# A post-norm decoder layer on one core: cross attention with its weights multiplied in pairs beforehand

## The chip, the cores and the metric

The kernel runs on one core of one Trainium2 chip. The metric is the device time of one execution in microseconds. PE is TensorE, DVE is VectorE, ACT is ScalarE, POOL is GpSimd, and SP is the engine whose queue issues nearly all DMAs.

## The reference, cut to what matters

Input `x` is (16, 256, 512), the context `ctx` likewise. Three sub-layers follow each other, each with a residual and a layer norm: causal self attention, cross attention to the context, and a routed mixture of eight experts. The change is in cross attention, where one 32 x 32 matrix serves all 16 heads:

```
q = x1.reshape(n, L, 16, 32) @ Wq.T      # per head, one Wq (32 x 32) for all heads
k = ctx.reshape(n, L, 16, 32) @ Wk.T
v = ctx.reshape(n, L, 16, 32) @ Wv.T
energy = where(mask == 0, -1e20, q . k)   # (heads, 256, 256)
out = softmax(energy / sqrt(512)) @ v     # heads side by side: (256, 512)
x2 = layernorm(x1 + out @ Wo.T + bo)
```

So q.k is x1_head (Wq^T Wk) ctx_head, and out @ Wo.T is (softmax @ ctx_head) (Wv^T Wo_head^T): both pairs of matrices can be multiplied before any token is read.

## The kernel before, in words

Two phases follow each other. The attention phase (up to about 1450 us of the span) does all of both attentions and the router's logits. The expert phase behind it selects tokens and runs the experts, and is not touched.

**The attention phase** is one software pipeline, an order written out by hand for each engine. Iteration i has a self slot (self attention of batch row i) and a cross slot (cross attention of row i - 1), each of 16 heads. Iterations run from -1 to 17; 3 to 14 are a hardware loop, the rest is unrolled. `parts(i)` says what an iteration holds. In a slot, PE does at step p: the scores of head p + 2 (L403, with the mask L400 or the causal part L407), in one step of four the transposed sums (L446), the transposes of head p's probabilities (L420), one "fill" if the step has one, and in one step of four the weighted values of the last four heads (L437). PE waits at L420 for ACT's exponential of head p (L730). That one waits for DVE's row maxima (L591, L594, L595). DVE's and ACT's steps run through the same p in a fixed order, so a fill's evacuation stands in one line with the row maxima and exponentials.

**The fills** are the other matrix work, through two PSUM banks used in turn (`FILLS`). In the self slot: kx0, kx1 (p 0, 1; the cross keys, `head_projection`, six matmuls L475 each from the split context `xt`); x1t0, x1t1 (p 2, 3; transposes of x1, L466, evacuated into `xt` as a high and a low part); qx0, qx1 (p 5, 6; the cross queries, L475 again, from `xt` into `qp`); wox0, wox1 (p 7, 8; the cross output projection, L459, 128x512 fp32); vx0, vx1 (p 9, 10; the cross values, four fp32 matmuls L514 each, shown as eight in the trace); x2t0, x2t1 and the router's logits (p 13 to 15). In the cross slot: yt0, yt1 (p 0, 1), the self projections q0, q1, k0, k1 (p 4 to 7, L486), wo0, wo1 (p 9, 10), v0, v1 (p 12, 14, L549).

**A "split" fill** is evacuated twice: ACT copies the high part (L749), DVE subtracts it from the PSUM bank for the low part (L628) and frees the bank.

**The stacks.** Queries and keys are brought into the layout of the scores by SP's queue: `stack` issues 32 DMAs of 128 KB per slot (L334), for cross attention first 16 for the keys, then 16 for the queries, and waits before each half for the low parts of its fills. PE's first scores of a slot wait for all 32.

**Sharing of tiles.** `xt` holds in turn the split context, x1 transposed, and the split input of the self projections; POOL writes the last (L894, L896) and the split context (L907, L909), and holds for qx1's matmuls to be done before it overwrites `xt`. `bdraw` holds the three 128 x 128 block-diagonal copies of Wq^T, Wk^T, Wv^T, and from iteration 2 on the logits.

**The start** loads the weights, splits them (L714 to L721 on ACT, L580 and L584 on DVE), and then iteration -1 has only the fills of the first row's self attention.

The lines that a sentence can't say:

```
for p in range(H):                          # PE, one slot
    if at(i, kind, p + 2): scores(*at(i, kind, p + 2))
    if p % HG == 2 and at(i, kind, p - 3): spread_sums(j, k, h // HG)
    if at(i, kind, p): transpose_probs(i, kind, p)
    filler(i, p)
    if p % HG == 0 and at(i, kind, p - 1): weigh(j, k, h // HG)
```

Of the kernel before, what the change touches and what calls it, by code (L numbers as in the profile page):

```python
# [59 lines left out]
def parts(i):  # L60
# [12 lines left out]
    ("qx0", "prep", "split"), ("qx1", "prep", "split"),  # L73
# [75 lines left out]
def attention_phase(nc, io, x2_dram, acc_dram, logit_dram):  # L149
    ctx = ExitStack()  # L150
    with ctx:
# [3 lines left out]
        def sem(name):  # L155
            return ctx.enter_context(nc.semaphore(name))
# [7 lines left out]
        bdq = [sb(f"bdq_{p}", [P, P], F32R) for p in ("hi", "lo")]  # L164
        bdk = [sb(f"bdk_{p}", [P, P], F32R) for p in ("hi", "lo")]
# [50 lines left out]
        wscaled = sem("wscaled")  # L216
        pool_zero = sem("pool_zero")
# [40 lines left out]
                for t in (xln, x1, x1res, x2)]  # L258

# [49 lines left out]
        def _(sp):  # L309
# [17 lines left out]
            def stack(kind, i, b):  # L327
                q, k = (qp, qs[kind], (0, 1, 0, 1)), (kp, ks[kind], (0, 0, 1, 1))
                for (src, dst, order), last in ((q, "q1"), (k, "k1")) if kind == "self" else ((k, "kx1"), (q, "qx1")):
# [55 lines left out]
        def _(pe):  # L385
            pe.wait_ge(consts_pool, 4)
            pe.wait_ge(wsplit, 6)
# [102 lines left out]

            def fill_first(i, p):
                have = parts(i)
                if p in (0, 1) and have["prep"]:
                    if p == 0:
                        pe.wait_ge(ctx_split, i)
                    head_projection(i, f"kx{p}", bdk, p)
# [4 lines left out]
                if p in (5, 6) and have["prep"]:  # L501
                    was_emptied(pe, i, f"x1t{p - 5}")
                    head_projection(i, f"qx{p - 5}", bdq, p - 5)
# [4 lines left out]
                if p in (9, 10) and have["prep"]:  # L508
                    t = p - 9
                    if t == 0:  # L510
                        pe.wait_ge(ld_ctx, i * 16)
                    ps, is_full = fill_bank(i, f"vx{t}")
                    for c in range(C):
                        last = nc.tensor.matmul(ps[:, c * P:(c + 1) * P], ctxt[:, c, t * P:(t + 1) * P], bdraw[:, 2, :],  # L514
                                                start=c == 0, stop=True, skip_group_check=True)
                    last.then_inc(is_full, 1)
# [13 lines left out]
            def fill_second(i, p):  # L530
# [14 lines left out]
                if p in (12, 14) and have["qkv"]:  # L545
                    t = (p - 12) // 2
                    ps, is_full = fill_bank(i, f"v{t}")
                    for c in range(C):
                        last = nc.tensor.matmul(ps[:, :], xtf[:, c, t * P:(t + 1) * P], wv[:, c, :],  # L549
                                                start=c == 0, stop=c == C - 1)  # L550
                    last.then_inc(is_full, 1)

# [22 lines left out]
        def _(dve):  # L575
# [6 lines left out]
            for n, bd in enumerate((bdq, bdk)):  # L582
                dve.wait_ge(wsplit_hi, 5 + n)
                nc.vector.tensor_tensor(bd[1][:], bdraw[:, n, :], bd[0][:].bitcast(F32), ALU.subtract).then_inc(wsplit, 1)  # L584
# [49 lines left out]
            def fill_first(i, p):  # L634
# [9 lines left out]
                if p in (6, 7) and have["prep"]:  # L644
                    low_pair(i, "qx", p - 6, qp)
# [24 lines left out]
            def fill_second(i, p):  # L670
                have = parts(i)
                if 5 <= p < 9 and have["qkv"]:
                    low_pair(i, "qk"[(p - 5) // 2], (p - 5) % 2, (qp, kp)[(p - 5) // 2])
                if p in (10, 11) and have["wo"]:
# [34 lines left out]
        def _(act):  # L709
# [7 lines left out]
            act.wait_ge(ld_w, 16 * (7 + 3 * HG))  # L717
            nc.scalar.mul(bdraw[:, 0, :], bdraw[:, 0, :], float(D) ** -0.5).then_inc(wscaled, 1)
            act.wait_ge(wscaled, 3)
            nc.scalar.copy(bdq[0][:], bdraw[:, 0, :]).then_inc(wsplit_hi, 1)  # L720
            nc.scalar.copy(bdk[0][:], bdraw[:, 1, :]).then_inc(wsplit_hi, 1)  # L721
# [39 lines left out]
            def fill_first(i, p):  # L761
# [9 lines left out]
                if p in (6, 7) and have["prep"]:  # L771
                    high_part(i, f"qx{p - 6}", pair(qp[0], p - 6))
# [9 lines left out]
            def fill_second(i, p):  # L782
# [22 lines left out]
                if 5 <= p < 9:  # L805
# [5 lines left out]
                    high_part(i, f"{name}{k}", pair(d[0], k))  # L811
                if p in (13, 15):
# [24 lines left out]
        def _(pool):  # L837
# [28 lines left out]
            def body(i):  # L866
# [23 lines left out]
                if have["qkv"]:  # L890
                    filled(pool, i, "qx1")
# [9 lines left out]
                if have["wo"]:  # L901
# [4 lines left out]
                    filled(pool, i, "qx1")  # L906
# [683 lines left out]
```

## Time and profile before

| | us |
|---|---|
| median of 3 runs | 2329.36 (2326.74 to 2329.88) |
| the profiled execution, its own time | 2323.3 |
| its span, first to last instruction | 2321.6 |
| busy: PE / PEld / DVE / ACT / POOL | 2054.3 / 1551.1 / 1269.6 / 1093.5 / 376.0 |

The profiled execution's own time is its span and 1.7 us around it. Busy PE is a modelled figure, since matmuls are pipelined: a row's duration holds the tail of the pipeline, and what a matmul costs in a dense row of them is the distance from one start to the next.

### The profile page before, as it was taken

What the parts mean: (1) busy time and instruction counts of PE and PEld (TensorE: products, weight loads), DVE (VectorE), ACT (ScalarE), POOL (GpSimd) and SP (SyncE); (2) the same over time, 40 slices, a digit from 0 to 9 for tenths busy, and PEclk for the clock granted to TensorE, in tenths of its full rate; (3) what the DMA queues carried; (4) which work ended last, traced back from release to release, by engine and by line L of the source; (5) the groups of instructions that cost most, each with busy time, mean ns of one, the idle gap of its engine ahead of it and who ended that gap; (6) DMA issues with size and microseconds to landing.
All of it is one profiled execution on the core that took longest, in us unless ns stands there. A gap on an engine that the chain in (4) does not pass through costs nothing. (4 is left out here: it accounts for less than half of the span.)

```text
span 2321.6 us, 42991 instructions
## 1 busy us (share of the span) xinstructions
PE 2054.3 (88%) x13618; PEld 1551.1 (67%) x13618; DVE 1269.6 (55%) x2823; ACT 1093.5 (47%) x3109; POOL 376.0 (16%) x476
## 2 busy tenths in 40 slices
PE   3779999999999999999999986159999999999996
PEld 2556766766676776676676654048788787887884
DVE  1355566566566556656656664663534445444466
ACT  2345565565565556556556543023444444434442
POOL 1111121211111112112121110010110101101033
PEclk9889999999999999999999998569999999999998
DMA  5364655546456356455554632222324424243274
GB/s 156 80 148 104 149 140 126 142 122 149 118 135 170 98 146 157 109 146 134 131 136 122 144 87 68 80 81 101 114 76 137 140 90 131 86 137 112 90 245 176
DMA packets 202250, 291.00 MB, mean 125 GB/s; under 512 B 22088, under 2 KB 159688, under 8 KB 193608
## 3 DMA queue, kind: packets, MB, share of 16 engines
q1 hardware_dynamic: 194952, 272.32, 42.9%
q0 software_dynamic: 7232, 17.83, 2.9%
q8 instruction: 37, 0.61, 0.1%
q14 instruction: 29, 0.24, 0.0%
HBM read 122.16 MB, written 33.69 MB: 67 GB/s over the span
## 5 line engine op out<-in xcount | busy, mean ns | idle before, releaser
L730 ACT ACTIVATE pr<-scores,nmax 128x256 f32<-128x256 f32 (+1 forms) x1024 | 450.9, 454 | 133.6 <-DVE nmax L591 66.8
L420 PE MATMUL probsT<-ident,pr 128*128 128x128 f32 x1792 | 290.2, 279 | 74.2 <-ACT pr L730 72.5
L603 DVE COPY pt<-probsT 128x512 f32<-128x512 f32 (+1 forms) x320 | 201.8, 631 | 185.1 <-PE outT L437 169.9
L1451 ACT ACTIVATE h<-h,b1t 128x512 f32<-128x512 f32 x128 | 88.0, 687 | 401.6 <-PE h L1198 396.3
L1338 DVE TENSOR_TENSOR h_lo<-h,h_hi 128x512 fp32r<-128x512 f32 x128 | 88.7, 693 | 329.1 <-ACT h_hi L1455 329.1
L420 PEld LDWEIGHTS probsT<-ident,pr 128*128 128x128 f32 x1792 | 198.4, 141 | 105.1 <-ACT pr L730 77.7
L730 ACT ACTIVATION_READ_ACCUMULATOR pr<-scores,nmax 128x1 f32 x1024 | 214.9, 210 | 0.0
L591 DVE TENSOR_REDUCE nmax<-scores 128x2 f32<-128x512 f32 x256 | 174.2, 681 | 72.6 <-PE scores L403 72.3
L1168 PE MATMUL y<-w_hi,h_hi 128*128 128x512 f32 x512 | 205.8, 402 | 0.9 <-DVE h_lo L1338 0.3
L1198 PE MATMUL h<-fxt_hi,w_hi 128*128 128x512 f32 x512 | 199.9, 391 | 1.5 <-DVE fxt_lo L1327 1.5
L1168 PE MATMUL y<-w_hi,h_lo 128*128 128x512 f32 x512 | 199.8, 390 | 0.0
L1168 PE MATMUL y<-w_lo,h_hi 128*128 128x512 f32 x512 | 199.6, 390 | 0.0
L1198 PE MATMUL h<-fxt_lo,w_hi 128*128 128x512 f32 x512 | 199.3, 389 | 0.0
L1198 PE MATMUL h<-fxt_hi,w_lo 128*128 128x512 f32 x512 | 199.2, 389 | 0.0
L862 POOL COPY rspread<-rinv 128x256 f32<-128x256 f32 x128 | 53.2, 416 | 885.6 <-DVE rinv L607 885.6
L403 PE MATMUL scores<-ks_self,qs_self 128*128 128x256 f32 x512 | 131.0, 337 | 27.6 <-DMA ks_self<-kp_lo 27.3
L403 PE MATMUL scores<-ks_cross,qs_cross 128*128 128x256 f32 x512 | 152.2, 379 | 0.0
L739 ACT COPY pt<-probsT 128x384 f32<-128x384 f32 (+1 forms) x192 | 100.3, 522 | 79.7 <-PE probsT L420 79.5
L403 PEld LDWEIGHTS scores<-ks_self,qs_self 128*128 128x128 f32 x512 | 80.0, 191 | 61.3 <-issue 29.3
L549 PE MATMUL fill<-wv,xtf 128*128 128x512 f32 x256 | 119.6, 611 | 0.0
L745 ACT COPY rsb<-outT 128x256 f32<-128x256 f32 x128 | 47.9, 374 | 152.1 <-PE outT L446 151.6
L1496 POOL DMA_INDIRECT xin<-x_rows,nidx x32 | 42.8, 1336 | 462.7 <-DVE nrv L1306 455.4
(222 smaller groups left out, 4462.5 us busy)
## 6 DMA issues: line engine op xcount, KB each, us to landing
w1raw<-in_w SPq DMA_DIRECT2D x32, 1024.0 KB, 6.4
w2raw<-in_w SPq DMA_DIRECT2D x32, 1024.0 KB, 4.8
qs_self<-qp_hi SPq DMA_DIRECT2D x128, 128.0 KB, 2.5
qs_self<-qp_lo SPq DMA_DIRECT2D x128, 128.0 KB, 2.6
ks_self<-kp_hi SPq DMA_DIRECT2D x128, 128.0 KB, 2.7
ks_self<-kp_lo SPq DMA_DIRECT2D x128, 128.0 KB, 3.0
ks_cross<-kp_hi SPq DMA_DIRECT2D x128, 128.0 KB, 2.6
ks_cross<-kp_lo SPq DMA_DIRECT2D x128, 128.0 KB, 2.8
```

Of the source, the lines that this page charges most:

```text
L403: last = nc.tensor.matmul(s[:, t * T:(t + 1) * T], qs[kind][:, h, t * P:(t + 1) * P], ks[kind][:, h, :], start=kind == "self" and t == 0, ...
L420: last = nc.tensor.transpose(ptp[h % 2][:, col:col + P], pr[h % 2][:, t * T + k * P:t * T + (k + 1) * P], ident[:])
L549: last = nc.tensor.matmul(ps[:, :], xtf[:, c, t * P:(t + 1) * P], wv[:, c, :], start=c == 0, stop=c == C - 1)
L591: last = nc.vector.tensor_reduce(nmax[:, h, :], s[:, :].rearrange("p (t k) -> p t k", t=TT), AX.X, ALU.max, negate=True)
L603: nc.vector.tensor_copy(pt[h % HG][:, 0:w], ptp[h % 2][:, 0:w]).then_inc(copied[h % 2], 1)
L730: last = nc.scalar.activation(pr[h % 2][:, t * T:t * T + w], score_bank(kind, h)[:, t * T:t * T + w], ACT.Exp, bias=nmax[:, h, t:t + 1], a ...
L739: nc.scalar.copy(pt[h % HG][:, 0:w], ptp[1][:, 0:w]).then_inc(copied[1], 1)
L862: nc.gpsimd.tensor_copy(rspread[:, :, :].rearrange("p t (h d) -> p (t h) d", d=HD), rinv[:, g, :, :].rearrange("p t h -> p (t h)").unsquee ...
L1168: last = nc.tensor.matmul(yp[s][:, :], hp[k][a][:, s * P:(s + 1) * P], w2[g % 2][x][:, m, :], start=f == 0 and n == 0, stop=f == FC - 1 an ...
L1198: last = nc.tensor.matmul(hps[k][:, :], w1[g % 2][a][:, c, m * P:(m + 1) * P], xt[x][:, c, :], start=c == 0 and n == 0, stop=c == C - 1 an ...
L1338: nc.vector.tensor_tensor(hp[f % 2][1][:], h[:, :], hp[f % 2][0][:].bitcast(F32), ALU.subtract).then_inc(h_split, 1)
L1451: nc.scalar.activation(h[:, :], hps[f % 2][:, :], ACT.Gelu_apprx_tanh, bias=b1t[:, e, f:f + 1]).then_inc(gelu, 1)
```

## The change

`Wq^T`, `Wk^T` and `Wv^T` are turned on PE in iteration -1 (`fuse_cross`, cross slot, p 9), through PSUM and ACT into `bdturn`. One matmul makes the fused query and key matrix (ACT scales it and splits it, DVE takes its low part at p 12), and four 128x512 matmuls multiply the value matrix into `wox`. PE waits at p 13 of iteration -1 for ACT's copies.

In every iteration from 1 to 16 the key fills kx0, kx1 use the fused matrix `bdqk`. The fills qx0, qx1 are gone on PE, ACT and DVE. The query half of the cross stack reads `xt` (x1 transposed, high and low) where it read `qp`, and waits for the low parts of x1t0, x1t1. POOL therefore waits for the cross stack to have landed, where it waited for qx1, before it overwrites `xt`. The value fills vx0, vx1 are four transposes each, with the identity, where they were four fp32 matmuls. At the start, PE waits for four low parts of weights where it waited for six, and ACT and DVE no longer split `bdq`, `bdk`.

The diff (the four new semaphores' lines are left out):

```
--- before.py
+++ after.py
@@ -70,7 +70,6 @@
 FILLS = [(n, p, k % 2, how) for k, (n, p, how) in enumerate([
     ("kx0", "prep", "split"), ("kx1", "prep", "split"),
     ("x1t0", "prep", "split"), ("x1t1", "prep", "split"),
-    ("qx0", "prep", "split"), ("qx1", "prep", "split"),
     ("wox0", "post", "sum"), ("wox1", "post", "sum"),
     ("vx0", "prep", "whole"), ("vx1", "prep", "whole"),
     ("x2t0", "post", "whole"), ("x2t1", "post", "whole"),
@@ -161,8 +160,7 @@
         wv = sb("wv", [P, C, D])
         wo = {"self": sb("wo", [P, C, D]), "cross": sb("wox", [P, C, D])}
         bdraw = sb("bdraw", [P, 3, P])
-        bdq = [sb(f"bdq_{p}", [P, P], F32R) for p in ("hi", "lo")]
-        bdk = [sb(f"bdk_{p}", [P, P], F32R) for p in ("hi", "lo")]
+        bdqk = [sb(f"bdqk_{p}", [P, P], F32R) for p in ("hi", "lo")]
         ws = sb("ws", [P, C, E])
         lnwb = sb("lnwb", [P, 2, C])
         bo = sb("bo", [P, D])
...
@@ -256,6 +258,8 @@
 
         raws = [t[:, :, :].rearrange("p t d -> p (t d)").rearrange("p (c n) -> p c n", c=C)
                 for t in (xln, x1, x1res, x2)]
+        bdturn = x2[:, 0, 0:3 * P].rearrange("p (n e) -> p n e", n=3)
+        fused_wox = [scp[2], ptp[0], ptp[1], orp]
 
         def steps(eng, body):
 
@@ -325,8 +329,9 @@
             sp.wait_ge(wsplit, 4)
 
             def stack(kind, i, b):
-                q, k = (qp, qs[kind], (0, 1, 0, 1)), (kp, ks[kind], (0, 0, 1, 1))
-                for (src, dst, order), last in ((q, "q1"), (k, "k1")) if kind == "self" else ((k, "kx1"), (q, "qx1")):
+                q = (qp if kind == "self" else xt, qs[kind], (0, 1, 0, 1))
+                k = (kp, ks[kind], (0, 0, 1, 1))
+                for (src, dst, order), last in ((q, "q1"), (k, "k1")) if kind == "self" else ((k, "kx1"), (q, "x1t1")):
                     was_emptied(sp, i, last[:-1] + "0")
                     was_emptied(sp, i, last)
                     for j, part in enumerate(order):
@@ -384,7 +389,7 @@
         @block.tensor
         def _(pe):
             pe.wait_ge(consts_pool, 4)
-            pe.wait_ge(wsplit, 6)
+            pe.wait_ge(wsplit, 4)
             pe.wait_ge(ld_w, 16 * (7 + 3 * HG))
 
             def scores(i, kind, h):
@@ -488,19 +493,29 @@
                                                     skip_group_check=True)
                 last.then_inc(is_full, 1)
 
+            def fuse_cross():
+
+                for n in range(3):
+                    last = nc.tensor.transpose(scp[0][:, n * P:(n + 1) * P], bdraw[:, n, :], ident[:])
+                last.then_inc(turned, 1)
+                pe.wait_ge(turned_sb, 1)
+                nc.tensor.matmul(scp[1][:, 0:P], bdturn[:, 1, :], bdturn[:, 0, :], start=True, stop=True).then_inc(fused, 1)
+                for c in range(C):
+                    nc.tensor.matmul(fused_wox[c][:, :], bdturn[:, 2, :], wo["cross"][:, c, :], start=True,
+                                     stop=True).then_inc(fused, 1)
+
             def fill_first(i, p):
                 have = parts(i)
+                if p == 0 and isinstance(i, int) and i == 1:
+                    pe.wait_ge(wsplit, 5)
                 if p in (0, 1) and have["prep"]:
                     if p == 0:
                         pe.wait_ge(ctx_split, i)
-                    head_projection(i, f"kx{p}", bdk, p)
+                    head_projection(i, f"kx{p}", bdqk, p)
                 if p in (2, 3) and have["prep"]:
                     if p == 2:
                         pe.wait_ge(done["x1"], i * TT)
                     transpose_chunks(i, f"x1t{p - 2}", x1, p - 2)
-                if p in (5, 6) and have["prep"]:
-                    was_emptied(pe, i, f"x1t{p - 5}")
-                    head_projection(i, f"qx{p - 5}", bdq, p - 5)
                 if p in (7, 8) and have["post"]:
                     if p == 7:
                         pe.wait_ge(normed, heads_before(i, "self", HG))
@@ -511,8 +526,7 @@
                         pe.wait_ge(ld_ctx, i * 16)
                     ps, is_full = fill_bank(i, f"vx{t}")
                     for c in range(C):
-                        last = nc.tensor.matmul(ps[:, c * P:(c + 1) * P], ctxt[:, c, t * P:(t + 1) * P], bdraw[:, 2, :],
-                                                start=c == 0, stop=True, skip_group_check=True)
+                        last = nc.tensor.transpose(ps[:, c * P:(c + 1) * P], ctxt[:, c, t * P:(t + 1) * P], ident[:])
                     last.then_inc(is_full, 1)
                 if p in (13, 14) and have["post"]:
                     if p == 13:
@@ -549,6 +563,10 @@
                         last = nc.tensor.matmul(ps[:, :], xtf[:, c, t * P:(t + 1) * P], wv[:, c, :],
                                                 start=c == 0, stop=c == C - 1)
                     last.then_inc(is_full, 1)
+                if p == 9 and isinstance(i, int) and i == FIRST:
+                    fuse_cross()
+                if p == 13 and isinstance(i, int) and i == FIRST:
+                    pe.wait_ge(fused_sb, 1 + C)
 
             def slot(i, kind, filler):
                 for p in range(H):
@@ -579,9 +597,6 @@
                 w, k = (wq, wk)[n // 2], n % 2
                 nc.vector.tensor_tensor(w[1][:, :, k * T:(k + 1) * T], raws[n], w[0][:, :, k * T:(k + 1) * T].bitcast(F32),
                                         ALU.subtract).then_inc(wsplit, 1)
-            for n, bd in enumerate((bdq, bdk)):
-                dve.wait_ge(wsplit_hi, 5 + n)
-                nc.vector.tensor_tensor(bd[1][:], bdraw[:, n, :], bd[0][:].bitcast(F32), ALU.subtract).then_inc(wsplit, 1)
 
             def row_max(i, kind, h):
 
@@ -641,8 +656,6 @@
                     if p == 4:
                         dve.wait_ge(ld_x, 16 * (i + 2))
                     ln_stats("y", xln, i + 1, p - 4)
-                if p in (6, 7) and have["prep"]:
-                    low_pair(i, "qx", p - 6, qp)
                 if p in (8, 9) and have["post"]:
                     t = p - 8
                     if t == 0:
@@ -671,6 +684,9 @@
                 have = parts(i)
                 if 5 <= p < 9 and have["qkv"]:
                     low_pair(i, "qk"[(p - 5) // 2], (p - 5) % 2, (qp, kp)[(p - 5) // 2])
+                if p == 12 and isinstance(i, int) and i == FIRST:
+                    dve.wait_ge(wsplit_hi, 5)
+                    nc.vector.tensor_tensor(bdqk[1][:], bdraw[:, 0, :], bdqk[0][:].bitcast(F32), ALU.subtract).then_inc(wsplit, 1)
                 if p in (10, 11) and have["wo"]:
                     t = p - 10
                     if t == 0:
@@ -714,11 +730,19 @@
                     nc.scalar.mul(raws[n], raws[n], float(HD) ** -0.5).then_inc(wscaled, 1)
                     act.wait_ge(wscaled, n + 1)
                 nc.scalar.copy(w[0][:, :, k * T:(k + 1) * T], raws[n]).then_inc(wsplit_hi, 1)
-            act.wait_ge(ld_w, 16 * (7 + 3 * HG))
-            nc.scalar.mul(bdraw[:, 0, :], bdraw[:, 0, :], float(D) ** -0.5).then_inc(wscaled, 1)
-            act.wait_ge(wscaled, 3)
-            nc.scalar.copy(bdq[0][:], bdraw[:, 0, :]).then_inc(wsplit_hi, 1)
-            nc.scalar.copy(bdk[0][:], bdraw[:, 1, :]).then_inc(wsplit_hi, 1)
+
+            def fuse_cross():
+
+                act.wait_ge(wsplit, 4)
+                act.wait_ge(turned, 1)
+                nc.scalar.copy(bdturn, scp[0][:, 0:3 * P].rearrange("p (n e) -> p n e", n=3)).then_inc(turned_sb, 1)
+                act.wait_ge(fused, 1)
+                nc.scalar.mul(bdraw[:, 0, :], scp[1][:, 0:P], float(D) ** -0.5).then_inc(fused_sb, 1)
+                for c in range(C):
+                    act.wait_ge(fused, 2 + c)
+                    nc.scalar.copy(wo["cross"][:, c, :], fused_wox[c][:, :]).then_inc(fused_sb, 1)
+                act.wait_ge(fused_sb, 1)
+                nc.scalar.copy(bdqk[0][:], bdraw[:, 0, :]).then_inc(wsplit_hi, 1)
 
             def exponentiate(i, kind, h):
 
@@ -768,8 +792,6 @@
                     if p == 3:
                         filled(act, i, "kx1")
                     high_part(i, f"x1t{p - 3}", pair(xt[0], p - 3))
-                if p in (6, 7) and have["prep"]:
-                    high_part(i, f"qx{p - 6}", pair(qp[0], p - 6))
                 if p in (10, 11) and have["prep"]:
                     if p == 10:
                         wait(act, weighted, heads_before(i, "self", HG))
@@ -809,6 +831,8 @@
                     if p == 5 and not have["prep"] and i >= 0:
                         act.wait_ge(stacked["self"], (i + 1) * 2 * HG * HG * 16)
                     high_part(i, f"{name}{k}", pair(d[0], k))
+                if p == 9 and isinstance(i, int) and i == FIRST:
+                    fuse_cross()
                 if p in (13, 15):
                     t = (p - 13) // 2
                     if t == 0 and have["self"]:
@@ -888,7 +912,8 @@
                     widen(i, "self", 2)
                     widen(i, "self", 3)
                 if have["qkv"]:
-                    filled(pool, i, "qx1")
+                    if have["prep"]:
+                        hold(pool, stacked["cross"], i * 2 * HG * HG * 16)
                     for k in range(2):
                         was_emptied(pool, i, f"yt{k}")
                         nc.gpsimd.tensor_copy(xt[0][:, 2 * k:2 * k + 2, :], xtf[:, 2 * k:2 * k + 2, :]).then_inc(y_high, 1)
@@ -903,7 +928,8 @@
 
                     hold(pool, ld_ctx, 16 * (i + 1))
                     filled(pool, i, "k1")
-                    filled(pool, i, "qx1")
+                    if have["prep"] and not have["qkv"]:
+                        hold(pool, stacked["cross"], i * 2 * HG * HG * 16)
                     nc.gpsimd.tensor_copy(xt[0][:, :, :], ctxt[:, :, :]).then_inc(ctx_high, 1)
                     hold(pool, ctx_high, i + 1)
                     nc.gpsimd.tensor_tensor(xt[1][:, :, :], ctxt[:, :, :], xt[0][:, :, :].bitcast(F32),
```

## Rows read from the trace of the kernel before

**Rows 1.** The page, busy time of each engine over the span.
```profile
PE 2054.3 (88%) x13618; PEld 1551.1 (67%) x13618; DVE 1269.6 (55%) x2823; ACT 1093.5 (47%) x3109; POOL 376.0 (16%) x476
```

**Rows 2.** Windows: us; busy PE, PEld, DVE, ACT, POOL; PEclk; DMA.
```profile
643.54:650.28 6.74, 6.08 (x58) 4.89 (x59) 6.53 (x21) 5.37 (x20) 0.85 (x3) 1.00 0.69 158
651.66:660.10 8.44, 8.44 (x41) 3.92 (x39) 4.00 (x11) 3.04 (x14) 0.40 (x1) 1.00 0.87 195
640.14:723.56 83.42, 78.88 (x587) 57.38 (x585) 51.25 (x119) 47.55 (x170) 15.64 (x22) 1.00 0.55 135
```

**Rows 3.** Timeline, PE, self slot of one loop iteration, heads 5 to 8.
```profile
647.38 0.37 PE L475 MATMUL fill<-xt_hi,bdq_hi 128*128 128x256 f32 x1
...
648.18 0.40 PE L403 MATMUL scores<-ks_self,qs_self 128*128 128x256 f32 x2
...
649.25 0.54 PE L420 MATMUL probsT<-ident,pr 128*128 128x128 f32 x3 [0.32 <-ACT pr L730]
...
651.27 0.55 PE L420 MATMUL probsT<-ident,pr 128*128 128x128 f32 x3 [0.41 <-ACT pr L730]
651.66 3.60 PE L459 MATMUL fill<-wox,ot_cross 128*128 128x512 f32 x8
```

**Rows 4.** Timeline of DVE, then of ACT, in the same stretch.
```profile
647.75 0.41 DVE L595 TENSOR_REDUCE nmax<-scores 128x1 f32<-128x256 f32 x1
...
649.86 0.41 DVE L595 TENSOR_REDUCE nmax<-scores 128x1 f32<-128x256 f32 x1
650.28 0.69 DVE L628 TENSOR_TENSOR qp_lo<-fill,qp_hi 128x512 fp32r<-128x512 f32 x1
...
648.20 0.37 ACT L730 ACTIVATE pr<-scores,nmax 128x128 f32<-128x128 f32 x1 [1.18 <-DVE nmax L595]
...
650.30 0.37 ACT L730 ACTIVATE pr<-scores,nmax 128x128 f32<-128x128 f32 x1
```

**Rows 5.** Timeline, PE: a fill of four transposes, then the value fill.
```profile
642.10 0.60 PE L466 MATMUL fill<-ident,x 128*128 128x128 f32 x4
642.45 0.48 PE L403 MATMUL scores<-ks_self,qs_self 128*128 128x256 f32 x2
...
660.91 1.06 PE L514 MATMUL fill<-bdraw,ctxt 128*128 128x128 f32 x8
661.72 0.48 PE L403 MATMUL scores<-ks_self,qs_self 128*128 128x256 f32 x2
```

**Rows 6.** Timeline of DVE, then ACT, behind the value fills.
```profile
663.85 0.41 DVE L595 TENSOR_REDUCE nmax<-scores 128x1 f32<-128x256 f32 x1
...
664.60 0.41 ACT L730 ACTIVATE pr<-scores,nmax 128x128 f32<-128x128 f32 x1
...
667.20 0.37 ACT L730 ACTIVATE pr<-scores,nmax 128x128 f32<-128x128 f32 x1 [0.46 <-DVE nmax L595]
```

**Rows 7.** Timeline of SP's queue and PE; then the DMA issues.
```profile
662.11 2.54 SPq L334 DMA_DIRECT2D qs_cross<-qp_lo  x4
...
668.18 0.38 PE L400 MATMUL scores<-maskb,identb 128*128 128x512 bf16 x1
...
qs_cross<-qp_lo SPq DMA_DIRECT2D x128, 128.0 KB, 3.0
```

**Rows 8.** Timeline of the start: DVE, then PE.
```profile
22.32 0.29 DVE L584 TENSOR_TENSOR bdq_lo<-bdraw,bdq_hi 128x128 fp32r<-128x128 f32 x1 [3.64 <-ACT bdq_hi L720]
...
22.73 0.68 DVE L616 BATCH_NORM_STATS2 stats_y<-xln 128x6 f32<-128x512 f32 x1
...
65.24 0.79 PE L403 MATMUL scores<-ks_self,qs_self 128*128 128x256 f32 x2 [15.86 <-DMA ks_self<-kp_lo]
```

**Rows 9.** Windows as in Rows 2: a sparse stretch, another, what followed it.
```profile
677.90:681.10 3.20, 1.79 (x14) 1.45 (x13) 2.27 (x6) 3.20 (x13) 1.88 (x2) 1.00 0.00 0
1370.70:1374.10 3.40, 1.63 (x10) 1.19 (x10) 3.40 (x4) 1.10 (x5) 1.82 (x1) 1.00 0.00 0
1374.20:1377.50 3.30, 3.07 (x21) 1.89 (x22) 1.00 (x4) 0.00 (x0) 0.40 (x1) 0.50 0.16 45
```

More of the change, by code:

```diff
@@ L163, in attention_phase @@
         bdraw = sb("bdraw", [P, 3, P])
-        bdq = [sb(f"bdq_{p}", [P, P], F32R) for p in ("hi", "lo")]
-        bdk = [sb(f"bdk_{p}", [P, P], F32R) for p in ("hi", "lo")]
+        bdqk = [sb(f"bdqk_{p}", [P, P], F32R) for p in ("hi", "lo")]
         ws = sb("ws", [P, C, E])
@@ L216, in attention_phase @@
         wscaled = sem("wscaled")
+        turned = sem("turned")
+        turned_sb = sem("turned_sb")
+        fused = sem("fused")
+        fused_sb = sem("fused_sb")
         pool_zero = sem("pool_zero")
@@ L327, in stack @@
             def stack(kind, i, b):
-                q, k = (qp, qs[kind], (0, 1, 0, 1)), (kp, ks[kind], (0, 0, 1, 1))
-                for (src, dst, order), last in ((q, "q1"), (k, "k1")) if kind == "self" else ((k, "kx1"), (q, "qx1")):
+                q = (qp if kind == "self" else xt, qs[kind], (0, 1, 0, 1))
+                k = (kp, ks[kind], (0, 0, 1, 1))
+                for (src, dst, order), last in ((q, "q1"), (k, "k1")) if kind == "self" else ((k, "kx1"), (q, "x1t1")):
                     was_emptied(sp, i, last[:-1] + "0")
@@ L489, in projection, with fuse_cross @@
                 last.then_inc(is_full, 1)
+            def fuse_cross():
+                for n in range(3):
+                    last = nc.tensor.transpose(scp[0][:, n * P:(n + 1) * P], bdraw[:, n, :], ident[:])
+                last.then_inc(turned, 1)
+                pe.wait_ge(turned_sb, 1)
+                nc.tensor.matmul(scp[1][:, 0:P], bdturn[:, 1, :], bdturn[:, 0, :], start=True, stop=True).then_inc(fused, 1)
+                for c in range(C):
+                    nc.tensor.matmul(fused_wox[c][:, :], bdturn[:, 2, :], wo["cross"][:, c, :], start=True,
+                                     stop=True).then_inc(fused, 1)
             def fill_first(i, p):
                 have = parts(i)
+                if p == 0 and isinstance(i, int) and i == 1:
+                    pe.wait_ge(wsplit, 5)
                 if p in (0, 1) and have["prep"]:
@@ L513, in fill_first @@
                     for c in range(C):
-                        last = nc.tensor.matmul(ps[:, c * P:(c + 1) * P], ctxt[:, c, t * P:(t + 1) * P], bdraw[:, 2, :],
-                                                start=c == 0, stop=True, skip_group_check=True)
+                        last = nc.tensor.transpose(ps[:, c * P:(c + 1) * P], ctxt[:, c, t * P:(t + 1) * P], ident[:])
                     last.then_inc(is_full, 1)
@@ L551, in fill_second @@
                     last.then_inc(is_full, 1)
+                if p == 9 and isinstance(i, int) and i == FIRST:
+                    fuse_cross()
+                if p == 13 and isinstance(i, int) and i == FIRST:
+                    pe.wait_ge(fused_sb, 1 + C)
             def slot(i, kind, filler):
@@ L673, in fill_second @@
                     low_pair(i, "qk"[(p - 5) // 2], (p - 5) % 2, (qp, kp)[(p - 5) // 2])
+                if p == 12 and isinstance(i, int) and i == FIRST:
+                    dve.wait_ge(wsplit_hi, 5)
+                    nc.vector.tensor_tensor(bdqk[1][:], bdraw[:, 0, :], bdqk[0][:].bitcast(F32), ALU.subtract).then_inc(wsplit, 1)
                 if p in (10, 11) and have["wo"]:
@@ L716, in _, with fuse_cross @@
                 nc.scalar.copy(w[0][:, :, k * T:(k + 1) * T], raws[n]).then_inc(wsplit_hi, 1)
[L717 to L721, printed above, removed]
+            def fuse_cross():
+                act.wait_ge(wsplit, 4)
+                act.wait_ge(turned, 1)
+                nc.scalar.copy(bdturn, scp[0][:, 0:3 * P].rearrange("p (n e) -> p n e", n=3)).then_inc(turned_sb, 1)
+                act.wait_ge(fused, 1)
+                nc.scalar.mul(bdraw[:, 0, :], scp[1][:, 0:P], float(D) ** -0.5).then_inc(fused_sb, 1)
+                for c in range(C):
+                    act.wait_ge(fused, 2 + c)
+                    nc.scalar.copy(wo["cross"][:, c, :], fused_wox[c][:, :]).then_inc(fused_sb, 1)
+                act.wait_ge(fused_sb, 1)
+                nc.scalar.copy(bdqk[0][:], bdraw[:, 0, :]).then_inc(wsplit_hi, 1)
             def exponentiate(i, kind, h):
@@ L811, in fill_second @@
                     high_part(i, f"{name}{k}", pair(d[0], k))
+                if p == 9 and isinstance(i, int) and i == FIRST:
+                    fuse_cross()
                 if p in (13, 15):
@@ L890, in body @@
                 if have["qkv"]:
-                    filled(pool, i, "qx1")
+                    if have["prep"]:
+                        hold(pool, stacked["cross"], i * 2 * HG * HG * 16)
                     for k in range(2):
@@ L905, in body @@
                     filled(pool, i, "k1")
-                    filled(pool, i, "qx1")
+                    if have["prep"] and not have["qkv"]:
+                        hold(pool, stacked["cross"], i * 2 * HG * HG * 16)
                     nc.gpsimd.tensor_copy(xt[0][:, :, :], ctxt[:, :, :]).then_inc(ctx_high, 1)
```

17 lines of the change are left out of this document (4 added, 13 removed).

## The prediction

> **What bounds the kernel now.** The page first [rows 1]: PE is busy for 88% of the span, the others for 55% and less. Then one loop iteration by stretches [rows 2]: 78.88 of 83.42 us have PE busy, which reads like a kernel bound by PE everywhere. It isn't. In the wox fills (651.66 to 660.10) PE is busy throughout and nobody else is; just before, from 643.54 to 650.28, DVE is busy for 6.53 of 6.74 us, the rest being the few tenths between dependent instructions. So the iteration has stretches with different limits, and the question is in which of them the removed work lies. The timelines of one iteration answer it; all twelve of the loop have the same order.
>
> Qx0 and qx1 lie at heads 5 and 6 of the self slot. PE does qx0 from 647.38 to 648.18 and still waits before the transposes of head 6 (649.25) and of head 7 (651.27), each time for ACT's exponential [rows 3]. ACT waits for DVE: head 6's exponential starts at 648.20, behind 1.18 us of idle, when its row maximum (647.75 + 0.41) is there; head 7's starts at 650.30, right behind 649.86 + 0.41 = 650.27 [rows 4]. DVE works without a wait up to there [rows 2], and no instruction of it ahead of 650.28 belongs to qx: the first qp_lo is the next one behind that row maximum [rows 4]. So what sets 651.66, the start of wox, is DVE's chain, and the change leaves it as it is.
>
> **The change, part by part.**
> *Query fills off PE.* Six matmuls in 0.80 us [rows 3], 1.6 us per iteration, 26 us over 16 iterations. All of it lies in front of waits that end when they did. Gain on the path: 0. Cover: DVE's chain of [rows 2, 4].
> *Query evacuations.* Two of 0.69 us off DVE [rows 4], two casts off ACT. DVE's first lies behind head 7's maximum, both beside the wox fills, where DVE is busy for 4.00 and ACT for 3.04 of 8.44 us [rows 2]. Gain 0.
> *Value fills.* A fill of four transposes takes 642.45 - 642.10 = 0.35 us, four fp32 matmuls 661.72 - 660.91 = 0.81 us [rows 5]: 0.46 us less, twice, at heads 9 and 10, where PE sets the pace. What is late next? Head 12's exponential starts at 664.60; its row maximum ends at 663.85 + 0.41 = 664.26 in an unbroken DVE sequence that starts with the weighting behind wox [rows 6]. So it can start at 664.30 and no earlier: 0.30 of 0.92 us is left. Head 14's exponential is held by DVE altogether (0.46 us of idle ahead of 667.20 [rows 6]), but PE runs later than it there, so 0.30 passes on to head 15, the logits and the cross slot, which hang on PE. Bounds: 0 (DVE eats all) and 0.92 us. I take 0.30. It counts in 14 iterations (in 1 and 16 PE stands before the first cross scores and waits for the stack): -4.2 us.
> *The stack.* Keys go first and SP's queue issues without a pause, so queries read from xt earlier change nothing: the last four issues start at 662.11 and are 2.54 us long, the last of them about 664.05, plus 3.0 us to landing: 667.05. PE comes at 668.18 [rows 7]. 1.1 us of slack; 0.30 fits, more than 1.1 would not.
> *POOL's new wait* for the stack's landing (667.05) stands ahead of its copies for the cross slot's yt fills, whose transposes come behind the logits. Queued behind it are those copies and later sums only. Cost 0.
> *The start.* PE, ACT and DVE get the fused products in iteration -1: three transposes, a matmul, four 512-column matmuls, five ACT copies, perhaps 6 us. PE idles for 15.86 us there until 65.24, for the self stack [rows 8], which covers it; without that cover it would cost the 6 us. DVE's two splits from 22.32 to 22.73 are gone [rows 8]: -0.4 if x has landed by then, 0 if not; I take -0.3.
> Sum of work and waits: -4.5 us.
>
> **The clock.** The change leaves PE with little to do where it waits. Today 647.38 to 651.66 is filled by twelve query matmuls. Without them PE issues head 8's scores at about 647.4 and the sums' transposes, is idle until 649.25, does transposes and scores until about 650.2, and is idle until 651.27. From 648.0 to 651.3 that is about 1.3 us of busy time in the profile's sense, an estimate from the durations in [rows 3]: head 6's transposes and head 9's scores 1.0 together, the rest tails. The trace has one stretch like this with work scattered in it: 1.63 us busy of 3.40 at a granted clock of 1.00, and the next 3.30 us at 0.50, 1.2 GHz; a stretch with 1.79 of 3.20, which comes in each iteration, kept 2.4 GHz [rows 9]. The new stretch is sparser than the one behind which the clock fell. What stands behind it is wox, bound by PE: 3.3 us at half rate, most of it on wox, cost about 1.6 us. Bounds: 0 (the clock holds) and 14 times 1.6 = 22.4 us. The stretch behind which it fell is a single case, and in the trace low stretches come where PE's work is thin, not behind each thin place, so I take half: 7 times 1.6 = +11.2 us.
> The Trainium skill (TensorE: Matmul & The Clock Gate, The HAM clock gate) puts it as the slow clock being the default and activity what releases it; by that, taking work from a waiting PE is not free.
>
> **Sum:** 2323.3 (the profiled execution, 6.1 below the median) - 4.5 + 11.2 = 2330.0. Against the median, 2329.4 + 6.7, I forecast 2336 us. The case's own range: 3 to 14 falls, -4.5 + 4.8 = +0.3 to +17.9 us, 2330 to 2347.
>
> **Rivals.**
> *The clock holds.* For: throughout the loop the clock is 1.00 today, through the sparse place of [rows 9] too; against: that place is busier. Then -4.5 us, 2325. It passes into the forecast where three falls eat the gain.
> *PE's removed work counts.* If my reading of the DVE chain is wrong (say DVE's sequence moves up with PE), heads 5 and 6 become shorter by up to 1.6 us and the value fills by 0.9. For: PE is busy 88% [rows 1]; against: [rows 4]. It would be capped by the stack, which lands 1.1 us ahead of PE [rows 7]: a new wait at the first cross scores. 14 x 1.1 = 15 us: 2314.
> The Trainium skill (Perfetto Trace Analysis, Identifying the Most-Contended Engine) says to work on the engine with the highest occupancy, for TensorE judged by its weight loads; with 67% against 55% [rows 1] that is still PE, and by that rule the whole 2.5 us x 14 = 35 us would come off, 2294. The trace of the stretch disagrees, and the stack's landing forbids it.
> *The change saves nothing and disturbs nothing:* the 0.30 is lost in DVE's order too: 2329.
>
> **How the numbers follow.** Clock falls: 0.5. Clock holds, -4.5: 0.32. Removed work counts: 0.1. Nothing moves: 0.08. A difference under 0.2% (4.7 us) can't be told from none here. Of the first case about 0.4 of 0.5 lies above +4.7 or close under it; I give slower 0.42. The second case sits on the lower bound, so half of its 0.32 goes to faster, with the third case's 0.1 and a little of the first: 0.28. The rest, 0.30, is within. The range for 8 in 10 takes in the clock holding and most of the falls: 2319 to 2344.
>
> **What would show it.** Each step in the changed kernel's loop: (1) wox starts as late behind the first key fill as before, with idle ahead of heads 6 and 7's transposes grown from 0.3 and 0.4 to over 1 us, released by ACT, and that by DVE's maxima; (2) vx fills of 0.35 us, and the exponential of head 12 right behind its maximum; (3) the first cross scores some 0.8 us behind the last landing; (4) granted clock 0.50 in stretches of about 3.4 us just behind heads 6 and 7 in some iterations, with wox matmuls half as fast. The prediction is wrong if the clock stays 1.00 in the loop (then 2325), or if wox starts earlier behind the slot's start (then the DVE chain was no bound).

## The result and the profile after

The changed kernel takes 2334.87 us (median; 2326.46 to 2339.04), the kernel before 2329.92 (2326.19 to 2332.44) beside it: a ratio of 1.0019, 95% interval 1.001 to 1.0028. It is slower by 0.19%, some 5 us; the forecast was 2336. The profiled execution took 2335.0 us with a span of 2333.3 and a mean granted clock of 0.955; the one before took 2323.3, 2321.6 and 0.964. That last one lies 6.6 us under the median of its kernel, while the changed kernel's lies at its median: the medians compare the kernels, and the two traces overstate the difference. The busy times fell on PE, PEld, DVE and ACT, to be held against [rows 1]:

```profile
PE 2038.2 (87%) x13311; PEld 1523.3 (65%) x13311; DVE 1248.4 (54%) x2790; ACT 1084.9 (46%) x3081; POOL 376.1 (16%) x476
```

So PE is busy for 16.1 us less by the page, and the span is 11.7 us longer. Where they went is seen first in the timeline of PE, changed kernel, the stretch of [rows 3]; the columns are the start, the duration, the engine, the line, the operation, and in brackets the idle time before it with its releaser:

```profile
640.37 0.37 PE L480 MATMUL fill<-xt_hi,bdqk_hi 128*128 128x256 f32 x1
...
651.85 0.54 PE L425 MATMUL probsT<-ident,pr 128*128 128x128 f32 x3 [1.03 <-ACT pr L754]
...
653.88 0.90 PE L425 MATMUL probsT<-ident,pr 128*128 128x128 f32 x3 [1.12 <-ACT pr L754]
654.57 4.77 PE L464 MATMUL fill<-wox,ot_cross 128*128 128x512 f32 x8
...
659.88 3.60 PE L464 MATMUL fill<-wox,ot_cross 128*128 128x512 f32 x8
...
665.00 0.60 PE L529 MATMUL fill<-ident,ctxt 128*128 128x128 f32 x4
665.35 0.48 PE L408 MATMUL scores<-ks_self,qs_self 128*128 128x256 f32 x2
...
672.03 0.38 PE L405 MATMUL scores<-maskb,identb 128*128 128x512 bf16 x1
```

The query fills are gone, and the waits ahead of head 6's and head 7's transposes have grown from 0.32 and 0.41 to 1.03 and 1.12 us. ACT's exponential still ends them, and DVE's row maximum ends ACT's wait, as in [rows 4]. ACT's two rows, then DVE's two:

```profile
650.81 0.37 ACT L754 ACTIVATE pr<-scores,nmax 128x128 f32<-128x128 f32 x1 [1.18 <-DVE nmax L610]
...
652.91 0.37 ACT L754 ACTIVATE pr<-scores,nmax 128x128 f32<-128x128 f32 x1 [0.54 <-DVE nmax L610]
```
```profile
650.36 0.42 DVE L610 TENSOR_REDUCE nmax<-scores 128x1 f32<-128x256 f32 x1
...
652.46 0.41 DVE L610 TENSOR_REDUCE nmax<-scores 128x1 f32<-128x256 f32 x1
```

Then the wox fill of eight matmuls is not 3.60 us long but 4.77, and its transposes ahead of it 0.90 instead of 0.55. The windows say why (columns as in Rows 2: length; busy PE, PEld, DVE, ACT, POOL; granted clock; DMA share; GB/s). The first three are this iteration, the last two the next one:

```profile
649.50:653.40 3.90, 2.23 (x19) 1.60 (x18) 3.69 (x13) 2.18 (x11) 0.89 (x2) 1.00 0.89 201
653.60:656.80 3.20, 2.92 (x6) 1.71 (x7) 2.15 (x7) 2.42 (x11) 0.40 (x1) 0.50 0.89 202
657.00:660.40 3.40, 3.40 (x15) 1.89 (x14) 1.02 (x3) 0.00 (x0) 0.00 (x0) 1.00 0.83 188
735.20:738.70 3.50, 1.61 (x15) 1.12 (x13) 3.40 (x12) 2.26 (x9) 0.89 (x2) 1.00 0.89 204
738.90:742.20 3.30, 3.23 (x6) 1.70 (x7) 1.94 (x6) 2.21 (x10) 0.40 (x1) 0.50 0.90 203
```

PE is busy for 2.23 of 3.90 us and for 1.61 of 3.50, and in the stretch behind each it has 1.2 GHz. In the loop this happens eight times, 3.4 us each, starting at 315.6, 400.9, 486.3, 653.5, 738.8, 824.2, 909.5 and 1244.0; in the trace of before the clock is full from 169.2 to 1374.2. This agrees with what the prediction took from the Trainium skill (TensorE: Matmul & The Clock Gate, The HAM clock gate): the work taken from a waiting PE was not free.

Cut at PE's first row of each kind in iterations 4 to 14, the traces give this table (us; worked out from the starts in the timelines, so 14.20 is 654.57 - 640.37 of the rows above). The last column counts the stretches at 0.50 in the loop, which is iterations 3 to 14. In iteration 3 the third time is longer in every kernel of the table (7.32 to 9.38), and is left out:

```
                                  kx0->wox0       wox0->vx0        vx0->first cross scores   falls
before                            13.86 to 13.89  9.25             7.30 to 7.31              0
after, no fall                    13.87 to 13.89  9.25 to 9.26     7.06 to 7.07
after, with a fall                13.88 to 14.20  10.42 to 10.95   7.06 to 7.07              8
after + spare matmuls, heads 5,6  13.88 to 13.89  9.25             7.06 to 7.07              0
before, value half alone          13.86 to 13.89  9.25             6.95                      0
before, statistics later          13.28 to 13.31  9.25             7.30                      1
after, statistics later           12.33 to 12.35  9.25 to 9.26     7.31 to 7.90              0
```

The one fall of the sixth row lies elsewhere: at the first cross scores of iteration 3, at 334.9, behind a single wait of 1.9 us.

From the kx0 of iteration 2 to that of iteration 15 (13 periods) the time went from 1088.3 to 1097.0 us: +8.7. Eight falls of about 1.65 are +13.2; 13 value steps of 0.24 are -3.1; what is left, -1.4, lies in the waits for the stacks, whose landings vary by some tenths from iteration to iteration. The remaining 3 us of +11.7 are -0.2 ahead of iteration 2 (q0 of the start at 32.06 instead of 32.89), +1.5 from the kx0 of iteration 15 to the load of the router's logits (1453.09 and 1463.16), and +1.6 behind it. The last two are not shown to come from the change. These stretches take 146.0 and 868.5 us in the trace of before, 147.5 and 870.1 in after, but also 149.0 and 870.2 in experiment 6, which is the kernel before with two statistics of DVE moved and nothing else. So a difference of this size comes without the change too.

### The profile page after: what moved, and what is told of

It is laid out like the page before. It is cut to its first block and busy times, and to the rows that moved or that the text cites. A ratio compares the mean times of both kernels' runs of the same rounds, so it can differ in the third digit from the quotient of the medians.

```text
span 2333.3 us, 42178 instructions
## 1 busy us (share of the span) xinstructions
PE 2038.2 (87%) x13311; PEld 1523.3 (65%) x13311; DVE 1248.4 (54%) x2790; ACT 1084.9 (46%) x3081; POOL 376.1 (16%) x476
## 5 line engine op out<-in xcount | busy, mean ns | idle before, releaser
L464 PE MATMUL fill<-wox,ot_cross 128*128 128x512 f32 x256 | 129.0, 653 | 1.3 <-DVE ot_cross L628 0.9
```

What stands on the lines that cost most here:

```text
L464: last = nc.tensor.matmul(ps[:, :], ot[kind][:, c, t * P:(t + 1) * P], w[:, c, :], start=c == 0, stop=c == C - 1)
```

## The experiments

"Spare" matmuls are matmuls whose result nothing reads.

**1. The clock, with PE's work put back.** After, plus six spare matmuls at each of heads 5 and 6: as much work as the query fills were, with no evacuation.

```
+                if p in (5, 6) and have["prep"]:
+                    was_emptied(pe, i, f"x1t{p - 5}")
+                    spare_work(f"x1t{p - 5}", p - 5)
```

> The changed kernel with the twelve removed query matmuls put back on PE alone at heads 5 and 6 of the self slot, into a PSUM bank that nobody reads (no evacuation, no use of the result: spare work only). Theory (the clock falls behind the sparse stretch and costs 1.7 us each time): no stretch at granted clock 0.50 inside the loop, value fills 9.25 us behind the start of wox in every iteration, first cross scores 7.06 us behind the value fills as in the changed kernel; time about 2326 to 2327 us, 3 to 4 below the kernel before (ratio 0.998 to 0.999) and 8 below the changed one. Rival (the slowdown is in POOL's or SP's new waits, or in the fused matrices): 2335 us as the changed kernel, or more for the added work.

2325.0 us, ratio 0.9989 (0.998 to 0.9998). No stretch of the loop is at 0.50. In the place of the first window above, 9.13 to 13.03 us behind kx0, PE is busy for 3.58 of 3.90 us instead of 2.23. The window that the prediction spoke of, 648.0 to 651.3, is this in the present kernel:

```profile
648.00:651.30 3.30, 2.58 (x22) 2.13 (x22) 3.20 (x11) 2.76 (x13) 0.88 (x2) 1.00 0.89 203
```

The table's row shows two things at once. Twelve matmuls more per iteration do not start wox any later, so on the path the query fills had cost nothing. And without the falls the change is a small gain: PE's lighter load at heads 5 and 6, and nothing else of the change, is what made it slower.

**2. The value half alone**, on the kernel before.

```
-                        last = nc.tensor.matmul(ps[:, c * P:(c + 1) * P], ctxt[:, c, t * P:(t + 1) * P], bdraw[:, 2, :],
-                                                start=c == 0, stop=True, skip_group_check=True)
+                        last = nc.tensor.transpose(ps[:, c * P:(c + 1) * P], ctxt[:, c, t * P:(t + 1) * P], ident[:])
```

> The kernel before with the value half of the change alone: the value and output matrices multiplied in iteration -1, vx0 and vx1 as transposes, query fills kept. Theory: 0.24 us per iteration from the value fills to the first cross scores, 14 iterations: 3.4 us less than the kernel before, ratio 0.9985, clock at 1.00 through the loop. Rival (transposes cool the clock too, or the saving was an accident of the phase): ratio 1.000 or above, stretches at 0.50.

2325.25 us, ratio 0.999 (0.9981 to 0.9999), no falls. The first cross scores come 0.35 us sooner behind vx0, but 13 periods together became only 1.6 us shorter. In iterations 4 to 14 the mean period fell by 0.21 (83.65 to 83.44). The other 0.13 were lost between the first self scores and the next kx0, 6.71 us apart here and 6.58 in before; why was not followed. Iteration 2 became 0.7 longer. The self stack is a bound in every iteration, with the first self scores 0.1 to 0.2 us behind its landing, but it does not take the gain: its first issue comes 10.3 us behind PE's first matmul of q0 in every kernel measured, and its landing 23.0 to 23.5 us behind that issue, so it moves with PE.

**3. The query half alone** (after, with the value fills as they were).

```
-                        last = nc.tensor.transpose(ps[:, c * P:(c + 1) * P], ctxt[:, c, t * P:(t + 1) * P], ident[:])
+                        last = nc.tensor.matmul(ps[:, c * P:(c + 1) * P], ctxt[:, c, t * P:(t + 1) * P], bdraw[:, 2, :],
+                                                start=c == 0, stop=True, skip_group_check=True)
```

> The changed kernel with the value half undone: vx0 and vx1 are fp32 matmuls with the block-diagonal value matrix again, no multiplied output matrix. Query fills stay removed. Theory: the falls of the clock come as in the changed kernel, some 5 to 11 in the loop at 1.7 us, and the 0.24 us per iteration is missing: ratio to the kernel before 1.003 to 1.006, some 2338 us. Rival (removed work counts by itself): ratio below 1.

2339.97 us, ratio 1.0042 (1.0024 to 1.006). The profiled execution, the slowest of its ten (2348.51 us), has eleven falls in the loop and one more in the same place of iteration 2; two of its windows:

```profile
745.70:748.90 3.20, 3.20 (x6) 1.68 (x7) 1.85 (x6) 2.13 (x9) 0.40 (x1) 0.50 0.90 204
831.00:834.20 3.20, 3.19 (x6) 1.71 (x7) 1.88 (x6) 2.15 (x9) 0.40 (x1) 0.50 0.90 204
```

With experiment 2 this splits the result: values 0.1% faster, queries 0.4% slower. Its runs spread over 19 us (2329.13 to 2348.51), those of experiment 1 over 6. The number of falls seems to differ from run to run. Only one execution is profiled, but the mean granted clock of each is on record: in this kernel it goes from 0.958 in the fastest to 0.951 in the slowest, in after from 0.960 (2326.46 us) to 0.952 (2339.04). The profiled executions of after, with eight falls, and of experiment 1, with none, have 0.955 and 0.961.

**4. The same spare work elsewhere**: twelve spare matmuls at the cross slot's head 2.

```
+                if p == 2 and have["qkv"] and have["prep"]:
+                    was_emptied(pe, i, "yt0")
+                    spare_work("yt0")
```

> The changed kernel with twelve spare matmuls of the same size (constant operands, result unread) at head 2 of the cross slot, where PE has 1.4 us of idle time ahead of head 3's transposes, and none at heads 5 and 6 of the self slot. Theory (the place counts): the clock still falls behind heads 6 and 7 of the self slot in about half of the iterations, ratio to the kernel before 1.001 to 1.004 as the changed kernel. Rival (the sum of PE's work over an iteration counts): no falls, ratio below 1.

2335.6 us, ratio 1.0032 (1.0022 to 1.0041); six falls in the loop stay, in the same place of the iteration. So it is the load just ahead of wox that counts, not PE's load per iteration.

**5. How little is enough**: six spare matmuls at head 6 alone.

```
+                if p == 6 and have["prep"]:
+                    was_emptied(pe, i, f"x1t{p - 5}")
+                    spare_work(f"x1t{p - 5}", p - 5)
```

> The changed kernel with six spare matmuls at head 6 alone, half of what the first experiment put back. Theory (it is the sparse stretch from head 6 to head 7 that counts): no fall in the loop, ratio 0.998 to 0.9995 as with twelve. Rival (all of the removed work is needed to hold the clock): some falls, ratio 1.000 to 1.002.

2324.88 us, ratio 0.9982 (0.997 to 0.9993), no falls in the loop. Half of the work is enough. The mean period of iterations 4 to 14 is 83.43 us for 83.65 in before: here about 0.22 of the 0.24 us of the value step reach the period.

**6 and 7. The chain that binds.** y's statistics (two of 0.68 us and their aggregates) stand in DVE's sequence at heads 4 and 5, ahead of the maxima that wox waits for. They are moved to heads 6 and 7, and their use from 7 to 8, first in the kernel before, then in after.

```
-                if p in (4, 5) and have["qkv"]:
-                    if p == 4:
+                if p in (6, 7) and have["qkv"]:
+                    if p == 6:
                         dve.wait_ge(ld_x, 16 * (i + 2))
-                    ln_stats("y", xln, i + 1, p - 4)
+                    ln_stats("y", xln, i + 1, p - 6)
+                if p == 8 and have["qkv"]:
+                    ln_apply("y", xln, i + 1)
...
-                if p == 7 and have["qkv"]:
-                    ln_apply("y", xln, i + 1)
```

In before:

> The kernel before with DVE's two statistics of the next row (L616, L618) moved from heads 4 and 5 to heads 6 and 7 of the self slot, and their use (L623) from head 7 to head 8; nothing else. Theory (DVE's chain sets the start of wox, and the query fills hide behind it): with 1.7 us less of DVE work ahead of head 7's maximum, what is late next is ACT's copy of qx0 ahead of head 7's exponential, so wox starts only 0.2 to 0.5 us earlier behind the first key fill (13.86 us before); ratio 0.997 to 0.999. Rival (DVE's chain is no bound): 13.86 as before, ratio 1.000 or above.

2323.78 us, ratio 0.9982 (0.9973 to 0.9992); wox starts 0.57 us sooner. In after:

> The same move in the changed kernel. Theory: the queries' removal now counts. Wox starts 1.2 to 1.5 us earlier behind the first key fill than the 13.88 us now; the landing of the cross stack caps what of it reaches the first cross scores at about 0.8 us per iteration (the slack of the changed kernel in iterations without a fall of the clock), a wait that shows as PE waiting for qs_cross. PE's idle time at heads 5 and 6 shrinks to below 1.5 us together, so few or no falls of the clock. Ratio to the kernel before 0.993 to 0.996, about 2316 us. Rival (removed query work never counts): 13.88 us and 1.001 as the changed kernel.

2314.57 us, ratio 0.9943 (0.9927 to 0.996), no fall in the loop. Wox starts 1.53 us sooner behind kx0. PE of this kernel in one iteration:

```profile
645.25 0.54 PE L425 MATMUL probsT<-ident,pr 128*128 128x128 f32 x3
...
646.64 0.55 PE L425 MATMUL probsT<-ident,pr 128*128 128x128 f32 x3 [0.48 <-ACT pr L754]
647.02 3.60 PE L464 MATMUL fill<-wox,ot_cross 128*128 128x512 f32 x8
...
656.27 0.60 PE L529 MATMUL fill<-ident,ctxt 128*128 128x128 f32 x4
...
664.07 0.39 PE L405 MATMUL scores<-maskb,identb 128*128 128x512 bf16 x1 [0.60 <-DMA qs_cross<-xt_lo]
```

The two long waits are gone, wox is 3.60 again, and a new wait stands at the first cross scores. The view of waits (engine, what waited and its line, for what; us in total, times, the longest), first before, then after, then this kernel:

```profile
PE scores L400 <- DMA qs_cross<-qp_lo: 11.5, 3, 6.3
```
```profile
PE scores L405 <- DMA qs_cross<-xt_lo: 17.0, 3, 9.1
```
```profile
PE scores L405 <- DMA qs_cross<-xt_lo: 23.6, 15, 9.0
```

From 3 waits to 15: the stack has become the bound there, in every iteration.

**8. What the query fills cost once that chain is short**: the kernel of experiment 7 (E7 from here on) plus six spare matmuls at head 5.

```
+                if p == 5 and have["prep"]:
+                    was_emptied(pe, i, f"x1t{p - 5}")
+                    spare_work(f"x1t{p - 5}", p - 5)
```

> The same with six spare matmuls (0.8 us, result unread) on PE at head 5. Theory: where the clock still fell in the previous kernel, it holds here; PE has room for them, or loses at most the slack that the stack's landing eats anyway: ratio within 0.001 of the previous kernel's. Rival (PE is now the bound at heads 5 and 6): ratio 0.003 to 0.005 higher.

2316.56 us, ratio 0.9949 (0.9934 to 0.9965), an interval that overlaps that of kernel E7. Wox starts 0.45 us later (12.80 behind kx0), and the wait for the stack shrinks by about as much: the mean period is 82.54 us for 82.56. So one fill's worth of work costs time at wox now, and the stack hides it.

**9 and 10. The stack itself.** To kernel E7: ACT issues the last 8 of the 16 DMAs of the cross queries, at heads 8 and 9 of the self slot.

```
+                if p in (8, 9) and have["prep"]:
+                    if p == 8:
+                        was_emptied(act, i, "x1t0")
+                        was_emptied(act, i, "x1t1")
+                        wait(act, scored, heads_before(i, "self"))
+                    stack_parts(nc.scalar, "cross", xt, qs["cross"], (0, 1, 0, 1), (p - 6,))
```

> The changed kernel with the statistics moved (as in the sixth experiment), and the last 8 of the 16 query DMAs of the cross stack issued by ACT at heads 8 and 9 of the self slot, where ACT stands idle beside the wox fills; SP issues the other 24. Theory (in the sixth experiment the landing of the cross stack is what the first cross scores wait for): the stack lands before PE comes, the wait for qs_cross goes, first cross scores 7.06 us behind the value fills again instead of 7.8; 0.75 us in each of 14 iterations and some 3 to 5 us in the two at the ends; ratio to the kernel before 0.987 to 0.991. Rival (ACT loses as much by issuing as PE gains, or DVE holds the heads behind the value fills): ratio 0.993 to 0.997.

(The sixth experiment of this text is number 7 here.) 2308.57 us, ratio 0.992 (0.9904 to 0.9937), the best median measured, and a little short of what was expected; the interval overlaps that of kernel E7 (0.9927 to 0.996). The mean period of iterations 4 to 14 went from 82.56 to 82.11 us. Against that, two falls came at the first cross scores of iterations 2 and 3 (253.9 and 335.8), the first behind a wait of 2.1 us, and these two iterations took 2.9 us more than in kernel E7. The DMA issues (median us from issue to landing last) show why the gain stayed small: kernel E7, then this one.

```profile
ks_cross<-kp_lo SPq DMA_DIRECT2D x128, 128.0 KB, 2.8
qs_cross<-xt_hi SPq DMA_DIRECT2D x128, 128.0 KB, 2.8
qs_cross<-xt_lo SPq DMA_DIRECT2D x128, 128.0 KB, 3.0
```
```profile
ks_cross<-kp_lo SPq DMA_DIRECT2D x128, 128.0 KB, 4.5
qs_cross<-xt_hi ACTq DMA_DIRECT2D x64, 128.0 KB, 4.5
...
qs_cross<-xt_lo SPq DMA_DIRECT2D x64, 128.0 KB, 6.4
```

The issues end sooner and each transfer takes longer, up to 6.4 us for 3.0. The last landing came only about 0.5 us sooner, and the first cross scores still stand 0.08 us behind it. In kernel E7 the DMA engines are busy for 85% of the stack's time:

```profile
641.00:662.00 21.00, 18.98 (x145) 12.05 (x143) 16.17 (x47) 13.17 (x51) 5.58 (x9) 1.00 0.85 191
```

In iteration 7 the stack was issued in 16.9 us instead of 20.9, and from its first issue to its last landing it took 22.9 us instead of 23.4. So for the most part it is the transfer and not the issuing that paces the stack. The Trainium skill (Trainium Kernel Development and Optimization, Key Constraints) has the queues of SP, ACT and POOL run on the same 16 DMA engines, so that issuing from several of them only saves issue time; the two DMA views above agree. Experiment 10 also has ACT issue the last 4 of the 16 self key DMAs:

```
-                    js = range(2) if last == "x1t1" else range(4) if last == "k1" else range(HG)
+                    js = range(2) if last == "x1t1" else range(3) if last == "k1" else range(HG)
```

> The same with the last 4 of the 16 key DMAs of the self stack issued by ACT at head 9 of the cross slot. Theory (the first self scores wait 0.1 to 1 us for the self stack in each iteration, in the kernel before too): another 0.3 to 0.5 us per iteration, 0.002 to 0.004 off the ratio of the previous kernel. Rival (PE arrives no earlier, or ACT is late for an exponential): ratio as the previous kernel's or up to 0.003 above.

2308.67 us, ratio 0.9915 (0.99 to 0.993): not to be told from the one ahead of it. The self stack landed 23.0 to 23.4 us behind its first issue, as before.

## Why the prediction was right, and where a size was off

The likeliest case came out: 2334.9 against 2336. The nearness is in part luck, since the number of falls was a guess. On the signs it gave most to "slower by over 0.2%"; the measured 0.19% lies just inside that bound, with an interval across it.

- *Query fills, gain 0:* right. kx0 to wox0 stayed at 13.86 to 13.89 us where the clock did not fall, and putting the work back (experiment 1) cost nothing. The bound was DVE's chain: shortening it (experiments 6 and 7) moved wox by 0.57 and 1.53 us.
- *Query evacuations, gain 0:* right in the result. In after, head 8's maximum moved into the room of DVE's qp_lo.
- *Value fills, -0.30 per iteration:* the mechanism right, the size off. 0.24 came at the first cross scores, and 0.22 of it reached the period where the clock held (experiment 5). Of experiment 2's 0.35, 0.21 did. Head 12's exponential stands right behind its maximum, as forecast (668.49 behind 668.04 + 0.41 in after).
- *The stack has 1.1 us of slack:* right (0.8 to 1.0 in after without a fall); with wox 1.53 us sooner, PE waits for it. SP's queue does issue without a pause, but it is not mainly the issuing that sets the landing: experiment 9 ended it 4 us sooner and landed only 0.5 us sooner.
- *The start, -0.3:* -0.8 between the two traces, which can't size it: q0 lies anywhere from 31.6 to 33.6 in the other kernels that have after's start. The fused products did not delay the self scores (64.28 for 65.24).
- *The clock, 7 falls of 1.6 us:* 8 falls of 1.65 in the profiled execution. The size per fall was worked out; the "half of 14" was a guess that happened to be near, and the counts of 8, 6 and 11 in the three kernels whose heads 5 and 6 were left thin show how wide it was open. The estimate of 1.3 us busy in 3.3 was near: in the same place of after (650.58 to 653.88) it is 1.15.
- *Outside the sum:* the two traces differ by another +1.5 and +1.6 us at the loop's end and in the expert phase, which is not shown to be of the change (above).
- *The rivals:* "the clock holds" is what experiments 1 and 5 made true: 2325.0 and 2324.9, for a forecast of 2325. "PE's removed work counts", capped by the stack, 2314, came true in its cap only when DVE's chain was shortened: kernel E7 took 2314.6, and its wait at the first cross scores is the cap. That the number fits to 1 us is luck: half a microsecond per iteration of it came with the moved statistics alone (experiment 6). The whole 2.5 us per iteration (2294), which the rule of the busiest engine would give, came in no kernel.

## What to carry to other kernels

Before taking work from an engine that waits, follow what ends its wait: if another engine's chain does, the work was free, and thinning it out can cost the clock of the dense stretch behind. Look at the granted clock on both sides of the place, and keep some work there (here six matmuls) or, better, shorten the chain that binds: then the same change paid 0.4% (0.9943 beside the 0.9982 of the shortened chain alone), where without that it cost 0.2%. When a chain is shortened, look at once for what lands next, and for a stack of DMAs tell issue from transfer by the time from issue to landing.

## What was not expected of the hardware

- The clock fell behind stretches whose single idle pieces were no longer than about 1.1 us (1.03 and 1.12), and six matmuls of 128x256 more prevented every fall in the loop of the profiled execution.
- It is not the same each time: of iterations with the same order of work, some had a fall and some none, eight with and four without in one execution. What picks them is open.
- A fall of 3.4 us cost 1.65 us ahead of vx0, and nearly all of it reached the period: in iterations 4 to 14 of after the mean is 84.97 us with a fall and 83.38 without.
- Giving a quarter of the stack's issues to a second engine stretched the slowest kind of its transfers from 3.0 to 6.4 us and moved the last landing by half a microsecond.
